# Attention scores of two heads as two matmuls on 64 array rows each, in place of one zero-padded operand

### What does this kernel compute?

```python
def attn_ref(x, Wq, bq, Wk, bk, Wv, bv, Wo, bo, W1, b1, W2, b2, ln1_w, ln1_b, ln2_w, ln2_b):
    # 16 heads of 16; window of 128 positions, causal
    band = (j > i) | (i - j > WINDOW)
    bias = jnp.where(band, NEG_INF, 0.0)
    h = layer_norm(x, ln1_w, ln1_b)
    q = (h @ Wq + bq).reshape(B, L, 16, 16); k = ...; v = ...
    scores = jnp.einsum('blhd,bmhd->bhlm', q, k) * scale + bias
    attn = jax.nn.softmax(scores, axis=-1)
    ctx = jnp.einsum('bhlm,bmhd->blhd', attn, v).reshape(B, L, D)
    x = x + ctx @ Wo + bo
    h2 = layer_norm(x, ln2_w, ln2_b)
    return x + gelu_tanh(h2 @ W1 + b1) @ W2 + b2

def ffn_ref(x, tile_sigs, W, b):
    # one of 8 experts for each position, chosen by a position code
    idx = jnp.argmax(pe @ sign(tile_sigs).T, axis=-1)
    return (x @ W[idx].T + b[idx])      # per position

x = x + attn_ref(_layernorm(x), ...)
x = x + ffn_ref(_layernorm(x), ...)
```

### Which lines change?

The queries of both heads of a pair lie in one operand of 128 rows, q_stack, without padding. The scores of a pair become units of two query blocks: for each block one matmul on array rows 0 to 63 and one on rows 64 to 127, with the outputs in different PSUM banks. The transposed scores of a pair become eight matmuls of 64 rows in place of four of 128 rows, again alternating between the halves. The banks, the layout of the probabilities, the order of the waits and the slices of the window cut follow. ScalarE copies the queries of a pair in one instruction in place of two, and the operand is no longer zeroed at the start. The number of score matmuls and the columns that each streams stay the same; the transposed matmuls are twice as many, with half the columns each.

```diff
@@ -64,6 +64,9 @@
 Q_STACK = ("hi", "lo", "hi")
 K_STACK = ("hi", "hi", "lo")
 MAX_ROW = 3 * HD
+
+HALF = P // 2
+HEAD = 8 * P
 
 
 def shape_constants():
@@ -127,7 +130,7 @@
         mix_bank = [ctx.enter_context(nc.psum_tensor(f"mix_bank{i}", [P, 512], F32)) for i in range(2)]
         input_bank = score_bank[0:2]
 
-        select_bank = [score_bank[0:2] + ffn_bank, ffn_bank + score_bank[2:4]]
+        select_bank = [score_bank[0:2] + ffn_bank, ffn_bank + [score_bank[1], score_bank[3]]]
 
         ident = sb("ident", [P, P])
         mask = sb("mask", [P, 2 * P])
@@ -158,11 +161,12 @@
         nT_l = sb("nT_l", [P, KD, L], F32R)
         qk_h = sb("qk_h", [P, 2, L], F32R)
         qk_l = sb("qk_l", [P, 2, L], F32R)
-        q_pad = sb("q_pad", [P, NPAIR, 2, L], F32R)
+        q_stack = sb("q_stack", [P, NPAIR, L], F32R)
         k_stack = sb("k_stack", [P, NPAIR, L], F32R)
         v_ones = sb("v_ones", [P, NT, NH * VW + HD])
 
-        probs = sb("probs", [P, 4, 7 * 2 * P])
+        probs = sb("probs", [P, 4, 2 * HEAD])
+        we_rest = sb("we_rest", [P, NE * KD * D], F32R)
         ctxT = sb("ctxT", [P, 4, L])
         cn_h = sb("cn_h", [P, KD, L], F32R)
         cn_l = sb("cn_l", [P, KD, L], F32R)
...
@@ -398,7 +401,7 @@
                             row = 64 * par + MAX_ROW + part
                             src = 8 * par + 4 * part
                             sp.dma_start(
-                                q_pad[row:row + 1, 4 * half:4 * half + 4, par, :].bitcast(F32),
+                                q_stack[row:row + 1, 4 * half:4 * half + 4, :].bitcast(F32),
                                 maxT[src:src + 4, :],
                             ).then_inc(max_rows[half], 16)
 
@@ -433,11 +436,10 @@
             nc.gpsimd.memset(minus_half[:, :, :], -0.5).then_inc(pool_step, 1)
             nc.gpsimd.memset(eps_col[:, :], EPS).then_inc(pool_step, 1)
             nc.gpsimd.memset(all_ones[:, :].bitcast(F32), 1.0).then_inc(pool_step, 1)
-            nc.gpsimd.memset(q_pad[:, :, :, :].bitcast(F32), 0.0).then_inc(pool_step, 1)
             pool.wait_ge(pool_step, 1)
             nc.gpsimd.memset(v_ones[:, :, 0:NH * VW].rearrange("p t (h w) -> p t h w", w=VW)[:, :, :, 0:1],
                              1.0).then_inc(pool_step, 1)
-            pool.wait_ge(pool_step, 6)
+            pool.wait_ge(pool_step, 5)
             nc.gpsimd.memset(scale2[:, :], 0.0).then_inc(ready, 1)
 
             def norm1(b):
@@ -504,18 +506,18 @@
 
                     until(pool, exp_done, b, NT * (p + 1))
                     apart(pool, "Pool")
-                    blocks = probs[:, p % 4, 0:12 * P].rearrange("p (a h q) -> p a h q", h=2, q=P)
-                    same, after = blocks[:, :, 0, :], blocks[:, :, 1, :]
-                    last = probs[:, p % 4, 12 * P:14 * P].rearrange("p (a q) -> p a q", q=P)
-
-                    for part, n, sign in ((same, 6, 1), (last, 2, 1), (after, 6, -1)):
+                    blocks = probs[:, p % 4, :].rearrange("p (a h q) -> p a h q", h=2, q=P)
+                    same = blocks[:, :, 0, :]
+                    after = [blocks[:, NT * par:NT * par + NT - 1, 1, :] for par in range(2)]
+
+                    for part, n, sign in ((same, 8, 1), (after[0], 3, -1), (after[1], 3, -1)):
                         done = nc.gpsimd.affine_select(
                             out=part, in_=part, compare_op=ALU.is_ge, fill=0.0,
                             base=0 if sign == 1 else WINDOW - P, pattern=[[0, n], [sign, P]],
                             channel_multiplier=-sign)
                     done.then_inc(probs_ready, 1)
 
-            pool.wait_ge(pool_step, 6)
+            pool.wait_ge(pool_step, 5)
             norm1(0)
 
             pool.wait_ge(ready, 2)
@@ -611,8 +613,7 @@
                 for p in pairs:
                     until(act, sel_ready, b, 2 * p + 1)
                     bank = select_bank[p // 4][(2 * p) % 4]
-                    nc.scalar.activation(q_pad[0:64, p, 0, :], bank[0:64, :], ACT.Copy)
-                    nc.scalar.activation(q_pad[64:P, p, 1, :], bank[64:P, :], ACT.Copy).then_inc(qsel_done, 1)
+                    nc.scalar.activation(q_stack[:, p, :], bank[:, :], ACT.Copy).then_inc(qsel_done, 1)
                     if p in ACT_K:
                         until(act, sel_ready, b, 2 * p + 2)
                         nc.scalar.activation(k_stack[:, p, :], select_bank[p // 4][(2 * p + 1) % 4][:, :], ACT.Identity,
@@ -631,14 +632,16 @@
                 nc.scalar.activation(maxT[:, :], mix_bank[half][0:16, :], ACT.Copy).then_inc(maxT_done, 1)
 
             def exps(b, p):
-                for kc in range(NT):
-                    until(act, sT_ready, b, NT * p + kc + 1)
-                    if kc == 0 and p >= 4 and p % 2 == 0:
-
-                        until(act, ctx_ready, b, p // 2 - 1)
-                    n = 4 * P if kc < NT - 1 else 2 * P
-                    nc.scalar.activation(probs[:, p % 4, 4 * P * kc:4 * P * kc + n], score_bank[kc][:, 0:n],
-                                         ACT.Exp, scale=SCALE).then_inc(exp_done, 1)
+                for u in range(2):
+                    n = 4 * P if u == 0 else 3 * P
+                    for par in range(2):
+                        until(act, sT_ready, b, NT * p + 2 * u + par + 1)
+                        if u == 0 and par == 0 and p >= 4 and p % 2 == 0:
+
+                            until(act, ctx_ready, b, p // 2 - 1)
+                        at_head = HEAD * par + 4 * P * u
+                        nc.scalar.activation(probs[:, p % 4, at_head:at_head + n], score_bank[2 * u + par][:, 0:n],
+                                             ACT.Exp, scale=SCALE).then_inc(exp_done, 1)
 
             def weights_hi():
                 for i in range(NE):
@@ -891,17 +894,21 @@
                 nc.vector.tensor_scalar(k_stack[:, p, :], select_bank[p // 4][(2 * p + 1) % 4][:, :],
                                         minus_one_rows[:, 0:1], None, ALU.add).then_inc(ksel_done, 1)
 
-            def head_max(b, h):
-                until(dve, s_ready, b, h + 1)
+            def unit_max(b, n):
+
+                until(dve, s_ready, b, n + 1)
                 apart(dve, "DVE")
-                for t in range(NT):
-                    bank = score_bank[2 * (h % 2) + t // 2]
-                    c0 = 2 * P * (t % 2)
-                    lo = P if t == 0 else 0
-                    block_ = bank[:, c0 + lo:c0 + 2 * P]
-                    last = nc.vector.tensor_tensor_reduce(
-                        out=block_, in0=block_, in1=mask[:, lo:2 * P],
-                        scale=1.0, scalar=LOWEST, op0=ALU.add, op1=ALU.max, accum_out=row_max[:, t, h:h + 1])
+                p, u = n // 2, n % 2
+                for par in range(2):
+                    for t in range(2 * u, 2 * u + 2):
+                        bank = score_bank[u + 2 * par]
+                        c0 = 2 * P * (t % 2)
+                        lo = P if t == 0 else 0
+                        block_ = bank[:, c0 + lo:c0 + 2 * P]
+                        h = 2 * p + par
+                        last = nc.vector.tensor_tensor_reduce(
+                            out=block_, in0=block_, in1=mask[:, lo:2 * P],
+                            scale=1.0, scalar=LOWEST, op0=ALU.add, op1=ALU.max, accum_out=row_max[:, t, h:h + 1])
                 last.then_inc(max_done, 1)
 
             def max_split(b, half):
...
@@ -1224,25 +1231,26 @@
                     mm(bank[:, :], sel[l][:, p % 4, :], qk_l[:, i, :], start=False, stop=True)\
                         .then_inc(sel_ready, 1)
 
-            def scores(b, h, c):
-
-                if h == 0 or h == 3:
-
-                    until_stacks(b, 0, NPAIR if h else 3)
-                    until_stacks(b, 1, NPAIR if h else 3)
-                if h == 1:
+            def scores(b, n, c):
+
+                if n == 0 or n == 3:
+
+                    until_stacks(b, 0, NPAIR if n else 3)
+                    until_stacks(b, 1, NPAIR if n else 3)
+                if n < 2:
                     if c is not None:
 
-                        until(pe, x2_done, c, 2)
-                elif h >= 2:
-                    until(pe, max_done, b, h - 1)
-                p = h // 2
-                for t in range(NT):
-                    bank = score_bank[2 * (h % 2) + t // 2]
+                        until(pe, x2_done, c, n + 1)
+                else:
+                    until(pe, max_done, b, n - 1)
+                p, u = n // 2, n % 2
+                for t in range(2 * u, 2 * u + 2):
                     c0 = 2 * P * (t % 2)
                     lo = P if t == 0 else 0
-                    last = mm(bank[:, c0 + lo:c0 + 2 * P], q_pad[:, p, h % 2, P * t:P * t + P],
-                              k_stack[:, p, P * (t - 1) + lo:P * (t + 1)], start=True, stop=True)
+                    for par in range(2):
+                        rows = slice(HALF * par, HALF * par + HALF)
```

(39 more changed lines are left out.)

### Where does the old version spend its time?

One profiled execution on the slowest core, in us unless ns is written; L12 is line 12 of the kernel. 1 busy time (PEld: TensorE's weight loads), 2 busy tenths in 40 slices (PEclk: granted clock), 3 DMA queues, 4 the chain that ended last, 5 costly groups with the idle time before them and its releaser, 6 DMA issues. The chain is left out here.

```text
span 2781.4 us, 55630 instructions
## 1 busy us (share of the span) xinstructions
PE 2580.8 (93%) x17200; PEld 2087.5 (75%) x17201; DVE 1727.3 (62%) x6957; ACT 1450.2 (52%) x2638; POOL 1285.9 (46%) x1720
## 2 busy tenths in 40 slices
PE   4899999999999999999999999999999999967775
PEld 4577777777777777777777777777777777757774
DVE  4566666666666666666666666666666666637775
ACT  0455555555555555555555555555555555525554
POOL 2244444444444444444444444444444444326777
PEclk9899999999999999999999999999999999988999
DMA  2000000000000000000000000000000000023431
GB/s 91 2 17 11 14 16 16 16 16 16 16 16 8 16 16 16 16 16 16 8 16 16 16 16 16 16 16 10 14 16 16 16 16 16 2 71 132 145 131 52
DMA packets 58148, 76.98 MB, mean 28 GB/s; under 512 B 11267, under 2 KB 48515, under 8 KB 57987
## 3 DMA queue, kind: packets, MB, share of 16 engines
q1 hardware_dynamic: 44100, 43.01, 4.6%
q0 software_dynamic: 14016, 33.59, 3.6%
HBM read 47.20 MB, written 37.75 MB: 31 GB/s over the span
## 5 line engine op out<-in xcount | busy, mean ns | idle before, releaser
L902 DVE CUSTOM_DVE_ANT_0 score_bank<-score_bank,mask 128x256 f32<-128x256 f32 (+1 forms) x2048 | 724.4, 423 | 78.7 <-PE score_bank L1244 78.2
L512 POOL TENSOR_SCALAR_AFFINE_SELECT probs<-probs 128x768 f32<-128x768 f32 (+1 forms) x768 | 517.6, 714 | 542.3 <-ACT probs L640 542.2
L640 ACT ACTIVATE probs<-score_bank 128x512 f32<-128x512 f32 (+1 forms) x1024 | 463.9, 566 | 378.1 <-PE score_bank L1302 378.1
L1285 PE MATMUL ffn_bank<-w,hidden 128*128 128x256 f32 x2048 | 497.8, 379 | 0.8 <-ACT hidden L623 0.8
L1285 PEld LDWEIGHTS ffn_bank<-w,hidden 128*128 128x128 f32 x2048 | 363.4, 190 | 41.6 <-ACT hidden L623 1.2
L933 DVE COPY ctxT<-mix_bank 128x512 f32<-128x512 f32 x128 | 88.5, 692 | 458.4 <-PE mix_bank L1318 458.4
L1244 PEld LDWEIGHTS score_bank<-k_stack,q_pad 128*128 128x128 f32 x2048 | 295.0, 192 | 91.3 <-DVE row_max L902 64.6
L1244 PE MATMUL score_bank<-k_stack,q_pad 128*128 128x256 f32 (+1 forms) x2048 | 342.5, 293 | 18.0 <-DVE row_max L902 16.0
L470 POOL TENSOR_TENSOR scale<-var,minus_half 128x4 f32<-128x4 f32 x32 | 33.5, 1046 | 587.2 <-DVE var L885 587.2
L1302 PE MATMUL score_bank<-q_pad,k_stack 128*128 128x512 f32 (+1 forms) x1024 | 302.3, 417 | 0.8 <-DVE row_max L902 0.4
L623 ACT ACTIVATE hidden<-ffn_bank,b_col 128x512 f32<-128x512 f32 x256 | 176.3, 689 | 240.9 <-PE ffn_bank L1130 240.5
(11 more groups left out here) (205 smaller groups left out, 5035.8 us busy)
## 6 DMA issues: line engine op xcount, KB each, us to landing
x_in<-in_L_attn_x SPq DMA_DIRECT2D x32, 512.0 KB, 3.3
attended<-y SPq DMA_DIRECT2D x32, 512.0 KB, 2.9
q_pad<-maxT SPq DMA_DIRECT2D x256, 8.0 KB
probs<-in_L_ffn_W SPq DMA_DIRECT2D x1, 2048.0 KB
hidden<-shape_constants SPq DMA_DIRECT2D x1, 1713.0 KB, 7.5
out_rows<-y,scatter_rows POOLq DMA_INDIRECT x80
out_rows<-x,scatter_rows POOLq DMA_INDIRECT x80
probs<-in_L_attn_W SPq DMA_DIRECT2D x1, 1024.0 KB, 10.3
```

The source lines that it names most:

```text
L512: done = nc.gpsimd.affine_select(out=part, in_=part, compare_op=ALU.is_ge, fill=0.0, base=0 if sign == 1 else WINDOW - P, pattern=[[0, n], ...
L640: nc.scalar.activation(probs[:, p % 4, 4 * P * kc:4 * P * kc + n], score_bank[kc][:, 0:n], ACT.Exp, scale=SCALE).then_inc(exp_done, 1)
L902: last = nc.vector.tensor_tensor_reduce(out=block_, in0=block_, in1=mask[:, lo:2 * P], scale=1.0, scalar=LOWEST, op0=ALU.add, op1=ALU.max, ...
L1285: last = mm(ffn_bank[t // 2][:, D * (t % 2):D * (t % 2) + D], hidden[:, m, P * t:P * t + P], w2[:, m, :], start=m == 0, stop=m == NM - 1)
```

### What were the times without the change?

| what | value |
|---|---|
| time, median of 3 (lowest, highest) | 2784.97 us (2783.53, 2786.01) |
| profiled execution, span | 2781.4 us |
| TensorE matmul busy | 2580.8 us, 93% |
| TensorE weight load busy | 2087.5 us, 75% |
| VectorE busy | 1727.3 us, 62% |
| ScalarE busy | 1450.2 us, 52% |
| GpSimd busy | 1285.9 us, 46% |
| scores (L1244) | 2048 matmuls, 342.5 us busy |
| transposed scores (L1302) | 1024 matmuls, 302.3 us busy |
| row maxima (L902), VectorE | 724.4 us busy, 78.7 us idle ahead of them, for the scores |
| exponentials (L640), ScalarE | 463.9 us busy, 378.1 us idle ahead of them, for the transposed scores |

### What did the forecast say?

TensorE, busy 93% of the span, was taken to set the pace. Scores +2.9 us, transposed scores -1.1 us and query copy some -0.3 us net about +1.4 us x 32 = +45 us: 2830 us, range 2620 to 2900.

### Faster or slower?

Run time went up by 1.0%.

The changed kernel takes 2813.69 us (median of 4 runs, 2812.28 to 2815.3) beside 2785.49 us of the kernel before in the same session: ratio 1.0102, 95% interval 1.0087 to 1.0116, so 28 us slower. The profiled executions are the slowest of the changed kernel's four and the fastest of the other's; their spans are 2813.4 us and 2781.4 us, 32 us apart.

The account below looks back on a forecast made before the run.

Parts of the forecast that it names:

- +2.9 us per sequence for the scores: Score groups: about 30 shape changes add 6.6 us per sequence, against 3.7 us saved by running two matmuls side by side.
- -1.1 us for the transposed scores: Transposed score groups: 3.7 us per sequence saved by overlap, against 2.6 us for about 12 shape changes.
- -0.3 us for the query copy: ScalarE's single query copy in place of two takes away some 0.3 us of TensorE's small waits.
- The other outcome that it named: Free changes between 128 and 64 rows, full overlap, some 5.5 of 7.4 us per sequence kept: about 2610 us; faster: 0.43.
- The price of one change: Each array shape change on TensorE costs 0.22 us, read from transposed groups ahead of context (1.16 us) and down projection (0.92 us).
- The overlap: Two 64-row matmuls run side by side, halving group times: 3.7 us saved per sequence for scores, 3.7 us for transposed scores.
- VectorE and the exponentials have slack: Around the scores, VectorE and the exponentials were taken not to decide the time; no size given.

### Why was the prediction right, and which of its terms were off?

**The direction and its reason held.** The forecast was 2830 us (2620 to 2900), slower with a chance of 0.52, because changing the array between 128 and 64 rows around nearly every score group would cost more than running two heads side by side saves. Measured: 2813.69 us against 2785.49 us, 28 us slower. The main cause is the changes of array shape around the score units. With the score matmuls alone put back on all 128 rows the kernel took 2794.04 us, 20 us less. In the score stage of a sequence, 36.46 us with 128 rows, the changes add 4.05 us (measured by putting both heads' matmuls on the same 64 rows, which keeps the shape and takes away the overlap: 40.51 us) and the overlap takes back 3.21 us (37.30 us in the changed kernel): +0.84 us net. Times 31 periods that is 26 of the 28 us. Of the 0.84 us, 0.56 us goes with the score units and 0.28 us with the change into the first transposed group, which stays when the score matmuls alone are put back.

**That the number came so near is partly luck.** The terms were +2.9 us per sequence for the scores, -1.1 us for the transposed scores and -0.3 us for the query copy, +1.5 us together (the prediction has +1.4). Measured are +0.84, -0.07 and nothing: one term was far too high, and two savings that did not come made up for part of it. The other outcome that it named, 2610 us if changes of shape cost nothing, lies outside its own range, although it gave a faster kernel a chance of 0.43.

**The price of one change was about right, their sum too high.** The prediction took 0.22 us for each change, 6.6 us per sequence for some 30 of them around the scores, from the way into the context matmuls. The stage shows 4.05 us. Where TensorE runs without a gap, a stay in the 64-row shape costs 0.42 us there and back (a chunk of up matmuls with its unit: 2.27 us with both heads on one half, 1.85 us with 128 rows), and 7 stays more per sequence cost 0.37 us each. That is 0.19 to 0.21 us for one change. The rows that the price was read from do not show it cleanly: one transposed group ahead of the context took 1.16 us, but the one ahead of the other context took 1.09 us, and those ahead of the down projection between 0.92 and 1.08 us. Three things that the traces show made the sum smaller; how much each of them took was not separated. The 16 units make 14 stays, not 16. With 128 rows TensorE waited for VectorE's row maxima at the end of the up projection (0.34 us ahead of one unit in the kernel before), and the changes of shape fill that wait: at the first part of the down projection the two kernels are level, 27.61 us and 27.59 us after the first score matmul, although a chunk with its unit had taken about 0.18 us more each time (2.03 and 1.85 us). And between parts of the down projection a stay cost 0.28 us in place of 0.42 us, for there too weight loads had waited for row maxima (0.20 us each in the kernel before). This is where +2.9 us per sequence became +0.84 us.

**The overlap was sized nearly rightly for the scores.** It was put at 3.7 us per sequence and measured at 3.21 us; a unit took 0.66 us on one half and 0.44 us on two.

**The transposed scores did not gain.** The step that failed is the -1.1 us per sequence for them; measured are 22.50 us before and 22.43 us after. It was the sum of 3.7 us saved by the overlap and 2.6 us for changes of shape. With both heads on the same half and on two halves, the stage took 24.47 and 22.43 us, so the overlap gave 2.04 us only. TensorE now runs into the exponentials: over the whole kernel it stands 28.2 us ahead of the transposed matmuls for them; in the kernel before, all waits ahead of the transposed matmuls came to 0.8 us. And a cost was left out altogether. With all matmuls on 128 rows, but cut into eight and with waits for two banks at a time, the stage took 23.65 us, 1.15 us more than before, and 22.94 us when the matmuls went head by head and each head waited for its own bank alone. So 0.71 us of it are the coarser waits with their order; the other 0.44 us go with eight matmuls and the new layout of the exponentials, which no run separates. The changes of shape in this stage add 24.47 - 23.65 = 0.82 us, less than the 2.6 us forecast, and the starts show that they partly fill the same waits: with both heads on the same half the four down matmuls behind a group take 1.06 us in place of 0.81 us with 128 rows, but the groups held up for exponentials take 1.07 us in place of 1.28 and 1.37 us.

**"VectorE and the exponentials have slack" was too simple.** VectorE's row maxima set the point where the down projection begins: the kernel before, the changed one and the two with the score matmuls on 128 rows all reach it 27.59 to 27.62 us after the first score matmul. Both engines have idle time on average, but not at the places where TensorE next needs them: the exponentials took a part of the transposed stage's gain, and when the units were issued two at a time TensorE stood 67.8 us for row maxima and the kernel took 2838.52 us.

**ScalarE's single query copy was worth nothing.** It was to take away 0.3 us per sequence. The wait for the query copy is indeed gone (0.28 us in one sequence of the kernel before), but the wait just behind it, for the key stack of VectorE, grew from 0.24 to 0.52 us. With all matmuls on 128 rows and the single copy in place, the score stage was the 36.46 us of the kernel before: its first chunk of the up projection started 0.15 us earlier (10.72 and 10.87 us after the first score matmul), but at the first part of the down projection nothing of that was left (27.62 and 27.61 us).

Timeline of TensorE before, then changed, the rows of one sequence that wait in this place:

```profile
1272.23 0.50 PE L1223 MATMUL score_bank<-qk_h,sel_qh 128*128 128x512 f32 x1 [0.28 <-ACT q_pad L615]
...
1273.67 0.74 PE L1130 MATMUL ffn_bank<-cn_h,w_h 128*128 128x512 f32 x2 [0.24 <-DVE k_stack L891]
```

```profile
1289.32 0.74 PE L1137 MATMUL ffn_bank<-cn_h,w_h 128*128 128x512 f32 x2 [0.52 <-DVE k_stack L894]
```

**The way to a faster kernel that was named did not come.** It needed free changes of shape; here each cost about 0.2 us on average, and the way into the first transposed group alone 0.28 us. What stays open is whether fewer stays, with VectorE's order adapted, would pay: the one attempt, units issued two at a time, brought in a larger wait and cannot tell.

### What carries over to other kernels?

Packing small matmuls into halves of the array pays by the length of the stay, not by the number of matmuls: here a stay cost 0.28 to 0.42 us there and back, with no weights loaded ahead across the change in the rows read, and four paired matmuls save only 0.22 us, eight 0.46 us. So count the stays first, and put packed groups next to each other before packing them. When the packing also makes waits coarser, or the group is already followed by an engine with little slack at that place, run the new order unpacked as a control: it shows what the order costs by itself (here 1.15 us per sequence in one stage and nothing in the other).

### What did the runs show that was not expected?

- With the units issued two at a time, TensorE stood still once for about 1.48 us in each sequence. In 9 of 31 periods the granted clock fell to 0.50 (the 1.2 GHz level) right behind that wait (once at 397.76 us, the wait having ended at 396.27 us), each time for about 1.5 us of lost time; in the others the same wait left it at 1.00. The changed kernel, with no wait above 0.53 us from 300 to 600 us and from 2000 to 2300 us, kept 1.00 there.
- The first period, from the first sequence's transposed scores to the second's, ran at a mean granted clock of 0.96 before and 0.91 after the change, and lost 2.6 us more than the later ones. Over all eight traces its length beside the kernel's own median period goes with its clock: 1.1 and 1.4 us shorter at 0.97 and 0.96 (the two kernels with all matmuls on 128 rows), 0.6 us shorter at 0.96 (before), 0.1 us longer at 0.94 (score matmuls on 128 rows), 2.0 us longer at 0.91 (changed, units cut in two, units two at a time), 2.4 us longer at 0.90 (both heads on one half). That speaks for the clock as the cause; no run changed the clock alone.
- Weight loads of the two halves ran in parallel: both started at 1232.23 us, the next two 0.11 us later.
